# Interference stage: pair products ahead of the next sum of squares, and a signal after two thirds of the strength terms

## Time and profile before

| | before |
|---|---|
| time, median of 3 runs | 3058.02 us (3057.39 to 3062.63) |
| the profiled execution: its own time, its span | 3061.48 us, 3059.6 us |
| TensorE matmuls busy | 2850.4 us, 93% of the span |
| VectorE busy | 1185.9 us, 39% |
| ScalarE busy | 915.5 us, 30% |
| first and last start of the interference stage's matmuls | 2404.1 and 2798.7 us |
| first matmul of the last stage (top layers) | 2874.66 us |

### The profile page before, as it was taken

How to read it: one execution, slowest core, us unless ns; L and a number is a source line. 1 busy time by engine, 2 the same in 40 slices (tenths; PEclk the granted TensorE clock), 3 DMA queues, 4 the chain that set the end, 5 groups by cost and what they waited for, 6 DMA issues and landing times. The chain is left out here.

```text
span 3059.6 us, 37661 instructions
## 1 busy us (share of the span) xinstructions
PE 2850.4 (93%) x14416; PEld 2321.7 (76%) x14416; DVE 1185.9 (39%) x1195; ACT 915.5 (30%) x1246; POOL 904.8 (30%) x629
## 2 busy tenths in 40 slices
PE   8999999999999999999889999999699898995497
PEld 6888877788888888888668888888588686774475
DVE  4233436633413103000033333333355288789516
ACT  2000011100312102000066555555332154545422
POOL 5555537565455545444340000000031000000010
PEclk9999999999999999999989999999899999998798
DMA  5212124421544425222231111110299655443200
GB/s 183 76 69 75 69 100 151 157 93 69 172 145 153 148 70 184 72 72 75 65 113 55 55 55 55 55 55 28 84 312 304 235 197 185 175 196 117 76 9 26
DMA packets 145277, 350.73 MB, mean 115 GB/s; under 512 B 14642, under 2 KB 51506, under 8 KB 131507
## 3 DMA queue, kind: packets, MB, share of 16 engines
q1 hardware_dynamic: 122882, 255.48, 25.7%
q10 hardware_dynamic: 19008, 85.99, 7.0%
q0 software_dynamic: 3328, 8.46, 0.9%
HBM read 242.92 MB, written 108.01 MB: 115 GB/s over the span
## 5 line engine op out<-in xcount | busy, mean ns | idle before, releaser
L220 PE MATMUL ps<-mov_hi,w_hi 128*128 128x512 f32 x2176 | 674.4, 391 | 21.6 <-DVE mov_lo L354 14.2
L220 PE MATMUL ps<-mov_lo,w_hi 128*128 128x512 f32 x2176 | 671.3, 390 | 0.0
L220 PE MATMUL ps<-mov_hi,w_lo 128*128 128x512 f32 x2176 | 670.9, 390 | 0.0
L196 POOL TENSOR_TENSOR w_hi<-w_stage,zeros 128x512 fp32r<-128x512 f32 x272 | 381.4, 1402 | 668.4 <-PE ps L220 506.2
L220 PEld LDWEIGHTS ps<-mov_hi,w_hi 128*128 128x128 f32 x2176 | 408.4, 188 | 111.6 <-issue 13.4
L220 PEld LDWEIGHTS ps<-mov_lo,w_hi 128*128 128x128 f32 x2176 | 409.5, 188 | 85.4
L220 PEld LDWEIGHTS ps<-mov_hi,w_lo 128*128 128x128 f32 x2176 | 409.1, 188 | 85.3
L199 POOL TENSOR_TENSOR w_lo<-w_stage,w_hi 128x512 fp32r<-128x512 f32 x272 | 425.6, 1565 | 21.3
L270 ACT ACTIVATE out_sb<-ps,bias_cols 128x1024 f32<-128x1024 f32 x68 | 76.0, 1117 | 1086.8 <-PE ps L220 1086.7
L1292 PE MATMUL ri_banks<-int_hi,a_parts 128*128 128x512 f32 x1024 | 331.7, 403 | 35.8 <-DMA a_parts<-attn_scratch 22.4
L917 POOL DMA_DIRECT2D int_stage<-in_int_w x16 | 10.7, 671 | 858.1 <-DVE o_lo L1032 644.7
(11 more groups left out here) (227 smaller groups left out, 3981.9 us busy)
## 6 DMA issues: line engine op xcount, KB each, us to landing
w_stage<-in_w_enc SPq DMA_DIRECT2D x272, 256.0 KB, 3.0
a_parts<-attn_scratch SPq DMA_DIRECT2D x64, 1024.0 KB, 5.4
u_scratch<-out_sb ACTq DMA_DIRECT2D x68, 512.0 KB, 2.6
attn_scratch<-attn_sb ACTq DMA_DIRECT2D x32, 1024.0 KB, 6.4
load_sb<-u_scratch SPq DMA_DIRECT2D x32, 512.0 KB, 5.4
h_scratch<-load_sb ACTq DMA_DIRECT2D x32, 512.0 KB, 5.1
load_sb<-h_scratch SPq DMA_DIRECT2D x32, 512.0 KB, 4.6
o_scratch<-o_sb SPq DMA_DIRECT2D x64, 256.0 KB, 2.0
```

The source lines that it names most:

```text
L196: pool.tensor_tensor(w[0][:, q, :], w_stage[:, q, :], zeros[:], ALU.add) \
L220: last = pe.matmul(ps[:, j, half * HALF:(half + 1) * HALF], w[wp][:, q, kk * P:(kk + 1) * P], mov[mp][:, k, half * HALF:(half + 1) * HALF] ...
```

```diff
+        terms_begun = sem("terms_begun")
...
                         else:
                             last = act.activation(terms[:, o, m, :], pair, ACT.Copy, scale=s_im)
+                    if o == 1:
+                        last.then_inc(terms_begun, 1)
                 last.then_inc(terms_done, 1)
...
-            def cosines(u):
+            def products(u):
                 dve.wait_ge(unit_done, u + 2)
                 dve.wait_ge(sup_done, u + 1)
...
                 last.then_inc(prods_done, 1)
 
+            def cosines(u):
                 dve.wait_ge(zero_done, u + 2)
...
             def superpose(u, j):
-                dve.wait_ge(terms_done, u + 3)
+                dve.wait_ge(terms_begun, u + 1)
                 dve.tensor_tensor(f, f, terms[:, 1, :, :], ALU.add).then_inc(f_begun, 1)
                 dve.wait_ge(f_begun, u + 1)
+                dve.wait_ge(terms_done, u + 3)
                 dve.tensor_tensor(f, f, terms[:, 2, :, :], ALU.add).then_inc(f_done, 1)
...
             def iteration(u, j):
+                products(u)
                 magnitudes(u + 1)
                 cosines(u)
                 unit_vectors(u + 1, 1 - j)
...
+            products(LAST)
             cosines(LAST)
             superpose(LAST, 1)
```

## The result

| | before | after |
|---|---|---|
| time, median | 3057.97 us (4 runs, 3057.39 to 3062.63) | 3031.35 us (4 runs, 3027.22 to 3035.02) |
| ratio after / before | | 0.9907, 95% interval 0.9893 to 0.9921 |
| the profiled execution: its own time, its span | 3061.48 us, 3059.6 us | 3027.22 us, 3025.4 us |
| first matmul of the last stage | 2874.66 us | 2842.11 us |

What follows compares the result with a forecast made beforehand. The prediction took a VectorE-ScalarE loop, not TensorE, as the bound. About 17 us from seven units, 9 to 10 from the first half and weight change, and 2 at the end gave 29 us: 3029 us, range 3021 to 3040.

Steps and rivals of the forecast that it cites:

- a loop between VectorE and ScalarE: Late in the stage: sets the pace at 24.01 us a unit; without VectorE's two waits about 21.5, 2.5 us less.
- That TensorE was not the bound: Late 24 us window: TensorE busy 20.48 us, VectorE 21.08; TensorE stalls behind the VectorE-ScalarE loop through banks and loads.
- Seven units in the second half: From unit 7's sum of squares to unit 14's: 2.5 us less per unit, about 17 us.
- First half and change of weights: Up to unit 7's squares: earlier weight split moves the chain up, but its loads meet unit 8's; 9 to 10 us kept.
- some 12: First half at TensorE's pace, about 22.4 us a unit: unit 5 ends some 12 us sooner, where the weights' split begins.
- The tail: End of the stage: only the term waits shrink, 0.7 us and about 1.3 of 5.39 us at the last unit.
- counter-case: Middle loads eat the lead, TensorE holds the second half near old pace: only tail's 2 us, 3056 us; within 0.2%: 0.05.
- The sum: Whole stage: the terms add up to 29 us, and the final stage starts that much earlier.

## Why the prediction was right

**The pace was set by a loop between VectorE and ScalarE, and the change took VectorE's idle time out of it.** This is the main cause of the measured gain. The prediction read two waits of VectorE per unit, 1.90 us for ScalarE's copy and squares and 0.69 us for the last strength terms, and let both vanish, so that a unit would fall from 24.0 us to about 21.5. It fell from 24.04 to 21.47 us, the mean of seven units, and VectorE's busy time went from 21.09 to 23.53 us in a window of 24, at the same work in all (1185.9 and 1184.2 us over the launch). That VectorE's work is the pace was shown by adding to it: one product of 1.23 us more per unit made seven units of the second half 8.84 us longer, 1.26 us each.

**Both parts count, the order more.** From unit 0's sum of squares to the last stage the kernel before took 443.6 us and the changed one 415.1. With the products moved and the signal left out it took 425.1 us (18.5 less than before), and with the signal and the old order 433.1 (10.5 less). They add up because they remove different waits of one loop: the order fills the wait for the squares, the signal removes the one for the terms. Moving work within an engine can gain this much because VectorE takes its operations in program order: the products were ready, and stood behind a sum of squares that waited. The Trainium skill says the same in "TensorE: Matmul & The Clock Gate", section "Architectural detail: the array is 16× 32×32, not 1× 128×128": the queues of ScalarE and VectorE are strictly first in, first out. The trace agrees: VectorE idled for 1.90 us in front of the squares, and the products, which need nothing of them, came after it.

**That TensorE was not the bound was right, but read from a window that flattered it.** The forecast compared 20.48 us of TensorE with 21.08 us of VectorE in a window of 24 us near the end of the stage. In the window 48 us earlier TensorE had 22.80 us and VectorE 21.09, so busy time alone would have named TensorE. What decided was who waited for whom: VectorE waited for ScalarE and ScalarE for VectorE. TensorE had 1.6 us to spare in a unit of 24.0 (it needs 22.4), less than the 2.6 us that the change took out.

**Seven units in the second half: about 17 us forecast, 18.0 measured.** 2.57 us came off each, 2.5 was the forecast. The forecast gave TensorE's 22.4 us as the pace of the first half and 21.5 us to the second, without a reason why TensorE does not hold the second half too. The trace after shows it: TensorE began unit 8, the first of the second half, at 2584 us, 28 us before the weights were all split, and lived off this lead, about 0.9 us less of it with each unit. It ended its last unit at 2776.1 us, and ScalarE came to copy that unit only at 2784.4.

**First half and change of weights: 9 to 10 us forecast, 8.8 measured.** TensorE's pace of 22.4 us took over in the first half, as forecast: six units from sum of squares to sum of squares were 22.40 us each. The split of the second half's weights began 12.5 us sooner relative to unit 0's squares ("some 12" was the forecast), and the prediction let 2 to 3 us of that be eaten by loads that meet. That 2 to 3 us was the term with the wrong size: from its first to its last operation on VectorE the split took 33.0 us in place of 26.4. In the changed kernel a piece of weights needed 9.0 us beside unit 8's loads; with these loads held back (3038.13 us in all) the same piece needed 3.6. That the total still held is due to the way from the end of the split to unit 6's weighting, which went from 19.86 to 16.97 us: there too the products fill a wait for unit 7's squares (2.04 us before), and the wait for the terms is gone. So 12.5 us of lead less 6.6 for the loads and plus 2.9 make the 8.8; the prediction had the loads too small and left the 2.9 out. The two errors nearly cancelled, and that this term of the sum came out close is luck. On such loads the Trainium skill states, in "DMA: Bandwidth & Descriptors", section "Issuing engines are not separate DMA queues", that DMAs of all issuing engines run on the same 16 DMA engines and interleave; these runs agree, with the 9.0 and 3.6 us for a piece issued by GpSimd beside loads issued by SyncE or without them.

**The tail: 2 us forecast, 1.95 measured.** In front of the last unit's squares VectorE was already busy without a gap, from splitting the measurement matrices, so the order gained nothing there. With the order alone units 13 to 15 took 49.76 us, against 49.75 before; with the signal alone 47.80, as in the changed kernel. Before, the two units' first sums of terms had waited 0.67 and 5.39 us. From weighting to weighting they became 0.77 and 1.18 us shorter, where 0.7 and about 1.3 were the forecast.

**What would have made it fail did not happen.** The forecast's counter-case was that the loads in the middle eat the lead and TensorE holds the second half near the old pace. TensorE gives 22.4 us per unit once it is late, as the run with unit 8's loads held back shows: TensorE began unit 8 there at 2605 us and not at 2584, and the stage was 8.6 us longer than in the changed kernel, 4.4 us in seven units and 5.3 us behind them. Even so this stage was 19.9 us shorter than before the change. So the counter-case's 3056 us was too high even where TensorE set the pace of the second half.

**The sum: 29 us forecast, 28.5 measured in the stage, 26.6 by the medians.** The forecast time was 3029 us, the measured median 3031.35. The 28.5 us come from one execution of each kernel. These two are 34.2 us apart in all: 4.0 us of it lie ahead of the stage and 1.7 us behind it, in code that the change does not touch, and in the six traces unit 0's squares stand between 2427.0 and 2433.8 us. That the medians differ from the stage for this reason alone is likely and not shown. Both 26.6 and 28.5 us lie within the interval of the ratio, 24 to 33 us.

## What to carry to other kernels

Where several engines work in a ring, the busiest one need not be the pace (here TensorE had 22.80 us of 24, VectorE 21.09). Follow in one unit's timeline who waits for whom around the ring, and look behind each of these waits for work that does not need what the engine waits for. Here moving that work ahead of the wait was worth the wait itself. It ends where the next engine's work is the pace: TensorE's 22.4 us held the first half, and the second half ran at VectorE's 21.5 us only as long as TensorE had a lead. A signal after the part of a result that the consumer needs first was worth the wait in front of it here (10.5 us in the stage), and the two steps added up because they remove different waits. Compare two traces from a common event near the change: the code ahead of it, unchanged, moved by a seventh of the gain here (4.03 us up to the stage, beside 28.5 us in it).

## What the runs showed that was not expected

The collision at the change of weights was not 2 to 3 us but 6.6: a piece of 512 KB took 8.6 to 11.0 us from its issue to its first use beside loads of four times 1,024 KB (three pieces in two runs), against 3.3 to 4.7 us for the pieces issued before or after these loads. It followed them when they were moved, from the third and fourth piece to the last. And TensorE has little to spare: with unit 8 delayed by some 20 us, it set the pace from unit 9 on, at 22.4 us. In that run its granted clock had meanwhile fallen to the lower of its two levels, 1.2 GHz. The windows of the run (length, busy us of the five engines with TensorE first, granted clock as a share of 2.4 GHz, DMA share, GB/s):

```profile
2584.00:2587.00 3.00, 0.46 (x2) 0.02 (x1) 0.11 (x1) 0.77 (x1) 0.53 (x1) 1.00 0.83 299
...
2599.00:2602.00 3.00, 0.00 (x0) 0.00 (x0) 1.27 (x2) 1.02 (x2) 0.53 (x1) 0.50 0.55 176
...
2611.00:2614.00 3.00, 3.00 (x9) 2.30 (x8) 3.00 (x3) 3.00 (x4) 0.00 (x0) 0.50 0.98 358
...
2617.00:2620.00 3.00, 3.00 (x15) 2.41 (x14) 3.00 (x5) 2.22 (x2) 0.00 (x0) 1.00 0.00 0
```

TensorE stood idle for 20.7 us up to 2605.17 us, and the granted clock was still 0.50 in its first windows of work, up to 2614 us: the rows count 9 matmuls in 3 us at 0.50 and 15 at 1.00.
